# Attention phase of a transformer block: the logits are issued two tiles ahead of the turned weights, and four large elementwise sums move from GpSimd to VectorE

### What does this kernel compute?

```python
def _L0_attn_ref(x, ...):          # x: (8, 1024, 128), layer-normed
    xn = _rms(x, w_norm_in)
    route_in = xn.mean(axis=1)
    ...                            # routing probabilities, an ema scan: ssm_out
    q1, q2 = xn @ slr_wq1, xn @ slr_wq2
    k1, k2 = xn @ slr_wk1, xn @ slr_wk2
    v = xn @ slr_wv
    a1 = softmax(einsum('bqd,bkd->bqk', q1, k1) * sc)
    a2 = softmax(einsum('bqd,bkd->bqk', q2, k2) * sc)
    ctx = einsum('bqk,bkd->bqd', a1 - slr_lam * a2, v)
    mixed = ssm_out + (p_medium + p_full)[:, None, None] * (ctx @ slr_wo)
    ...
    out = concatenate([mixed, xn], axis=-1) @ mix_w
    out = residual + _rms(out, w_norm_out)
    ...                            # + 0.1 * context of the batch mean ("bus")

x = x + 0.5 * ffn(_layernorm(x))
x = x + attn(_layernorm(x))
x = x + 0.5 * ffn(_layernorm(x))
```

### Which lines change?

The order of the loops, a third buffer, and who makes the large sums.

- The logits of tile n+2 are issued ahead of the turning of tile n (before: those of n+1). The exponentials and their small companions get three buffers in place of two.
- ScalarE's order in a tile is: scale n+1, copy the turned weights of n, exponentials of n+2. Before it was: exponentials of n+1, copy of n, scale n+1.
- VectorE's order is: coefficients n+1, maxima of n+2, weighted sum n+1, then the copies out of PSUM and the step. Before it was: maxima n+1, coefficients n+1, a copy, weighted sum n+1, the step, a copy.
- Four sums of 128x1024 for each batch (two for the experts' results, one for Y, one for the output) go from GpSimd to VectorE. GpSimd keeps the roots.
- TensorE mixes ahead of the step rather than behind it, ScalarE's Y and xn are split in halves over four tiles, and the last statistics of a batch are taken seven tiles after its last sum.

```diff
@@ -950,7 +950,7 @@
         rsum = sb("rsum", [P, 2])
         ema_in = sb("ema_in", [P, SEQ])
         ssmT = sb("ssmT", [P, 3, SEQ])
-        Ex = sb("Ex", [P, 2, 2, SEQ])
+        Ex = sb("Ex", [P, 3, 2, SEQ])
         PT = sb("PT", [P, 2, TT, 2 * P])
         CT = sb("CT", [DH, 2, 2 * P])
         O = sb("O", [P, 2, TT, D])
@@ -962,8 +962,8 @@
         arow = sb("arow", [1, NL])
         arcn = sb("arcn", [1, 4])
         acol = sb("acol", [NL, 1])
-        nmax, esum = sb("nmax", [P, 2, 2]), sb("esum", [P, 2, 2])
-        rec, coef = sb("rec", [P, 2]), sb("coef", [P, 2, 2])
+        nmax, esum = sb("nmax", [P, 3, 2]), sb("esum", [P, 3, 2])
+        rec, coef = sb("rec", [P, 2]), sb("coef", [P, 3, 2])
         ss = sb("ss", [P, 2, TT])
         ms, rr = sb("ms", [P, TT]), sb("rr", [P, TT])
         busc = sb("busc", [P, 4])
@@ -1014,12 +1014,14 @@
                 rows = ytok[r * T:r * T + T, :].rearrange("(t p) d -> p t d", p=P)[:, b * TT:b * TT + TT, :]
                 sp.dma_start(yy[:, b % 2, r, :, :], rows).then_inc(yy_in[b % 2], 16)
 
-        def pool_sum(pool, b):
-            pool.wait_ge(yy_in[b % 2], 32 * (b // 2 + 1))
-            nc.gpsimd.tensor_tensor(yy[:, b % 2, 0, :, :], yy[:, b % 2, 0, :, :], yy[:, b % 2, 1, :, :],
+        def dve_sum(dve, b):
+            dve.wait_ge(yy_in[b % 2], 32 * (b // 2 + 1))
+            nc.vector.tensor_tensor(yy[:, b % 2, 0, :, :], yy[:, b % 2, 0, :, :], yy[:, b % 2, 1, :, :],
                                     ALU.add).then_inc(yy_done, 1)
-            pool.wait_ge(yy_done, b + 1)
-            nc.gpsimd.tensor_tensor(x_of(b), x_of(b), yy[:, b % 2, 0, :, :], ALU.add).then_inc(xc_done, 1)
+
+        def dve_add(dve, b):
+            dve.wait_ge(yy_done, b + 1)
+            nc.vector.tensor_tensor(x_of(b), x_of(b), yy[:, b % 2, 0, :, :], ALU.add).then_inc(xc_done, 1)
 
         def dve_st(dve, b):
             dve.wait_ge(xc_done, b + 1)
...
@@ -1047,6 +1049,8 @@
 
             q, var, mean = b % 2, stats[:, b * TT:b * TT + TT, 1], stats[:, b * TT:b * TT + TT, 0]
             pool.wait_ge(st_done, b + 1)
+            if b >= 1:
+                pool.wait_ge(roots_done, b)
             if b >= 2:
                 pool.wait_ge(xn_done, 2 * b - 2)
             link(nc.gpsimd.tensor_scalar(tmp[:, :], var, LN_EPS, None, ALU.add))
@@ -1058,28 +1062,28 @@
             link(nc.gpsimd.tensor_tensor(tmp[:, :], mean, rstd[:, q, :], ALU.mult))
             nc.gpsimd.tensor_scalar(nmr[:, q, :], tmp[:, :], -1.0, None, ALU.mult).then_inc(roots_done, 1)
 
-        def act_y(act, b):
-            act.wait_ge(roots_done, b + 1)
-            if b >= 1:
-                act.wait_ge(r1_ready, b)
-                act.wait_ge(xr_done, b)
-            for t in range(TT):
+        def act_y(act, b, h):
+            if h == 0:
+                act.wait_ge(roots_done, b + 1)
+                if b >= 1:
+                    act.wait_ge(r1_ready, b)
+                    act.wait_ge(xr_done, b)
+            for t in range(4 * h, 4 * h + 4):
                 i = nc.scalar.activation(Y[:, t, :], X[:, b * TT + t, :], ACT.Identity,
                                          scale=rstd[:, b % 2, t:t + 1], bias=nmr[:, b % 2, t:t + 1])
             i.then_inc(y_done, 1)
 
-        def act_xn(act, b):
-            act.wait_ge(y_done, b + 1)
-            if b >= 1:
+        def act_xn(act, b, h):
+            act.wait_ge(y_done, 2 * b + h + 1)
+            if h == 0 and b >= 1:
                 act.wait_ge(xT_ready, 2 * b)
-            for t in range(TT):
+            for t in range(4 * h, 4 * h + 4):
                 i = nc.scalar.activation(xn[:, t, :], Y[:, t, :], ACT.Copy, scale=rmsin[:, b % 2, t:t + 1])
-                if t % 4 == 3:
-                    i.then_inc(xn_done, 1)
-
-        def pool_xr(pool, b):
-            pool.wait_ge(y_done, b + 1)
-            nc.gpsimd.tensor_tensor(x_of(b), x_of(b), Y[:, :, :], ALU.add).then_inc(xr_done, 1)
+            i.then_inc(xn_done, 1)
+
+        def dve_xr(dve, b):
+            dve.wait_ge(y_done, 2 * b + 2)
+            nc.vector.tensor_tensor(x_of(b), x_of(b), Y[:, :, :], ALU.add).then_inc(xr_done, 1)
 
 
@@ -1251,40 +1255,40 @@
 
         def dve_max(dve, n, m):
             dve.wait_ge(s_ready[m], n + 1)
-            nc.vector.tensor_reduce(nmax[:, n % 2, m:m + 1], psE[:, m, :], AX.X, ALU.max, negate=True).then_inc(max_done[m], 1)
+            nc.vector.tensor_reduce(nmax[:, n % 3, m:m + 1], psE[:, m, :], AX.X, ALU.max, negate=True).then_inc(max_done[m], 1)
 
         def act_ex(act, n, m):
             act.wait_ge(max_done[m], n + 1)
-            if n >= 2:
-                act.wait_ge(pc_done, n - 1)
+            if n >= 3:
+                act.wait_ge(pc_done, n - 2)
                 if m == 1:
-                    act.wait_ge(pt_ready, n - 1)
-            nc.scalar.activation(Ex[:, n % 2, m, :], psE[:, m, :], ACT.Exp, bias=nmax[:, n % 2, m:m + 1],
-                                 accum_out=esum[:, n % 2, m:m + 1]).then_inc(ex_done[m], 1)
+                    act.wait_ge(pt_ready, n - 2)
+            nc.scalar.activation(Ex[:, n % 3, m, :], psE[:, m, :], ACT.Exp, bias=nmax[:, n % 3, m:m + 1],
+                                 accum_out=esum[:, n % 3, m:m + 1]).then_inc(ex_done[m], 1)
 
         def dve_coef(dve, n):
             dve.wait_ge(ex_done[0], n + 1)
             dve.wait_ge(ex_done[1], n + 1)
-            nc.vector.reciprocal(rec[:, :], esum[:, n % 2, :]).then_inc(rec_done, 1)
+            nc.vector.reciprocal(rec[:, :], esum[:, n % 3, :]).then_inc(rec_done, 1)
             dve.wait_ge(rec_done, n + 1)
             dve.wait_ge(pl_done, n // TT + 1)
-            nc.vector.tensor_tensor(coef[:, n % 2, :], rec[:, :], pl[:, n // TT % 2, :], ALU.mult).then_inc(coef_done, 1)
+            nc.vector.tensor_tensor(coef[:, n % 3, :], rec[:, :], pl[:, n // TT % 2, :], ALU.mult).then_inc(coef_done, 1)
 
         def act_scale(act, n):
             act.wait_ge(coef_done, n + 1)
-            nc.scalar.activation(Ex[:, n % 2, 0, :], Ex[:, n % 2, 0, :], ACT.Copy,
-                                 scale=coef[:, n % 2, 0:1]).then_inc(sc_done, 1)
+            nc.scalar.activation(Ex[:, n % 3, 0, :], Ex[:, n % 3, 0, :], ACT.Copy,
+                                 scale=coef[:, n % 3, 0:1]).then_inc(sc_done, 1)
 
         def dve_pc(dve, n):
             dve.wait_ge(sc_done, n + 1)
             dve.wait_ge(coef_done, n + 1)
-            nc.vector.scalar_tensor_tensor(out=Ex[:, n % 2, 1, :], in0=Ex[:, n % 2, 1, :], scalar=coef[:, n % 2, 1:2],
-                                           in1=Ex[:, n % 2, 0, :], op0=ALU.mult, op1=ALU.add).then_inc(pc_done, 1)
+            nc.vector.scalar_tensor_tensor(out=Ex[:, n % 3, 1, :], in0=Ex[:, n % 3, 1, :], scalar=coef[:, n % 3, 1:2],
+                                           in1=Ex[:, n % 3, 0, :], op0=ALU.mult, op1=ALU.add).then_inc(pc_done, 1)
 
         def pe_pt(pe, n):
             pe.wait_ge(pc_done, n + 1)
             for k in range(TT):
-                i = nc.tensor.transpose(psS[:, k // 4, tile_cols(k % 4)], Ex[:, n % 2, 1, tile_cols(k)], ident[:, :])
+                i = nc.tensor.transpose(psS[:, k // 4, tile_cols(k % 4)], Ex[:, n % 3, 1, tile_cols(k)], ident[:, :])
             i.then_inc(pt_ready, 1)
 
@@ -1390,10 +1394,10 @@
                 i = nc.vector.tensor_scalar(pubb[:, :], A["ones"][:, :], psM[:, 0:1], 0.1, ALU.mult, ALU.mult)
             i.then_inc(bus_done, 1)
 
-        def pool_x(pool, b):
-            pool.wait_ge(xr_done, b + 1)
-            pool.wait_ge(bus_ready, 4 * b + 1)
-            nc.gpsimd.tensor_tensor(O[:, b % 2, :, :], x_of(b), O[:, b % 2, :, :], ALU.add).then_inc(xa_done, 1)
+        def dve_xa(dve, b):
+            dve.wait_ge(xr_done, b + 1)
+            dve.wait_ge(bus_ready, 4 * b + 1)
+            nc.vector.tensor_tensor(O[:, b % 2, :, :], x_of(b), O[:, b % 2, :, :], ALU.add).then_inc(xa_done, 1)
 
         def dve_x(dve, b):
             dve.wait_ge(xa_done, b + 1)
@@ -1424,10 +1428,11 @@
                     psS_free(pe, 0, step - 1)
                 pe_step(pe, 0, step)
             pe_s(pe, 0)
+            pe_s(pe, 1)
             for n in range(NT):
                 b, t = n // TT, n % TT
-                if n + 1 < NT:
-                    pe_s(pe, n + 1)
+                if n + 2 < NT:
+                    pe_s(pe, n + 2)
                 if b + 1 < BATCH and 1 <= t <= STEPS:
                     psS_free(pe, b + 1, t - 1)
                 elif n >= 1:
@@ -1437,11 +1442,11 @@
                 pe_pt(pe, n)
                 if t % 2 == 0 and n >= 2:
                     pe_pv(pe, n // 2 - 1)
+                if t % 2 == 1 and n >= 3:
+                    pe_mix(pe, (n - 3) // 2)
                 if b + 1 < BATCH and t < STEPS:
                     pe.wait_ge(pt_done, n + 1)
                     pe_step(pe, b + 1, t)
-                if t % 2 == 1 and n >= 3:
-                    pe_mix(pe, (n - 3) // 2)
                 if b >= 1 and t in (4, 5, 6, 7):
```

(81 more changed lines are left out.)

### What did one profiled run look like?

The page is one execution under the profiler, slowest core; times in us unless marked ns, Lnnn a source line. Parts: engine busy times, 40 slices in busy tenths (PEclk is TensorE's granted clock), DMA queues, the critical chain, the costliest instruction groups (busy, mean ns, idle before and its releaser), DMA issues. The chain is left out here.

```text
span 1961.9 us, 22305 instructions
## 1 busy us (share of the span) xinstructions
PE 1435.5 (73%) x6294; PEld 1090.0 (56%) x6294; DVE 1158.0 (59%) x2924; ACT 980.8 (50%) x1971; POOL 723.2 (37%) x700
## 2 busy tenths in 40 slices
PE   2279998999525777776768687777416999899970
PEld 2257776777424555555546455554415777677750
DVE  7767885666324655565655555555545788566641
ACT  2246665777325454545463646445103666567650
POOL 2746776444441011111111110000175677634443
PEclk9999999999856767676766767677557999999995
DMA  9666667666130000000000000000016666676629
GB/s 309 252 227 197 218 214 239 227 225 226 41 102 22 0 22 0 22 1 22 1 1 1 1 1 0 1 1 1 6 46 223 191 215 218 234 239 223 227 80 257
DMA packets 109418, 232.04 MB, mean 118 GB/s; under 512 B 15792, under 2 KB 65776, under 8 KB 98288
## 3 DMA queue, kind: packets, MB, share of 16 engines
q1 hardware_dynamic: 90176, 192.85, 30.8%
q0 software_dynamic: 18176, 37.52, 5.4%
q10 hardware_dynamic: 944, 0.25, 0.1%
HBM read 171.51 MB, written 59.06 MB: 118 GB/s over the span
## 5 line engine op out<-in xcount | busy, mean ns | idle before, releaser
L563 POOL DMA_INDIRECT ytok<-ffn_ysb,ffn_rowid x312 | 312.7, 1002 | 325.4 <-ACT ffn_ysb L310 245.8
L508 DVE TENSOR_TENSOR ffn_hl<-ffn_h,ffn_hh 128x512 fp32r<-128x512 f32 x312 | 216.0, 692 | 166.1 <-ACT ffn_hh L296 163.3
L557 POOL DMA_INDIRECT xsort<-ffn_xnd,ffn_sidx x256 | 261.9, 1023 | 137.4 <-issue 77.1
L296 ACT ACTIVATE ffn_hh<-ffn_h 128x512 fp32r<-128x512 f32 x312 | 197.2, 632 | 226.2 <-DVE ffn_h L503 225.3
L503 DVE TENSOR_TENSOR ffn_h<-ffn_rg,ffn_psU 128x512 f32<-128x512 f32 x312 | 213.0, 683 | 75.9 <-PE ffn_psU L174 60.2
L289 ACT ACTIVATE ffn_rg<-ffn_psG 128x512 f32<-128x512 f32 x312 | 184.4, 591 | 78.1 <-PE ffn_psG L174 77.4
L1262 ACT ACTIVATE at_Ex<-at_psE,at_nmax 128x1024 f32<-128x1024 f32 x128 | 142.2, 1111 | 155.6 <-DVE at_nmax L1254 155.6
L1353 POOL TENSOR_TENSOR at_rr<-at_ms,a_half 128x8 f32<-128x8 f32 x8 | 13.3, 1661 | 415.4 <-DVE at_ms L1349 415.4
L1254 DVE TENSOR_REDUCE at_nmax<-at_psE 128x1 f32<-128x1024 f32 x128 | 150.2, 1214 | 24.2 <-PE at_psE L1248 24.2
L172 PE MATMUL ffn_psG<-ffn_xsh,ffn_W 128*128 128x512 f32 x312 | 140.5, 450 | 0.0
L244 PE MATMUL ffn_psY<-ffn_hh,ffn_W 128*128 128x512 f32 x312 | 129.8, 416 | 13.6 <-ACT ffn_yTs L302 13.3
(11 more groups left out here) (251 smaller groups left out, 2943.3 us busy)
## 6 DMA issues: line engine op xcount, KB each, us to landing
ffn_W<-wsplit SPq DMA_DIRECT2D x78, 1024.0 KB, 5.2
ffn_W<-wsplit SPq DMA_DIRECT2D x78, 512.0 KB, 3.8
ffn_xs<-xsort SPq DMA_DIRECT2D x78, 260.0 KB, 3.8
wsplit<-ffn_W SPq DMA_DIRECT2D x8, 1536.0 KB, 7.5
at_yy<-ytok SPq DMA_DIRECT2D x16, 512.0 KB, 5.4
ffn_ysb<-ytok SPq DMA_DIRECT2D x16, 512.0 KB, 6.6
ffn_ysb<-in_weights SPq DMA_DIRECT2D x8, 768.0 KB, 9.0
ytok<-ffn_ysb,ffn_rowid POOLq DMA_INDIRECT x312, 3.3
```

The lines of the kernel that those rows point to most:

```text
L296: nc.scalar.activation(hh[:, i % 2, f, :], h[:, n % 2, :], ACT.Copy).then_inc(hh_done, 1)
L508: nc.vector.tensor_tensor(hl[:, i % 2, f, :], h[:, n % 2, :], hh[:, i % 2, f, :].bitcast(F32), ALU.subtract).then_inc(hl_done, 1)
L557: pool.indirect_dma_start(xsort, bass.IndirectOffsetOnAxis(ap=sidx[:, t, r:r + 1], axis=0), xnd[:, ring(t), r, :], None).then_inc(scattere ...
L563: pool.indirect_dma_start(ytok, bass.IndirectOffsetOnAxis(ap=rowid[:, i, c:c + 1], axis=0), ysb[:, i % YR, c, :], None).then_inc(sent[i % ...
```

### How long did it take before?

| | before |
|---|---|
| median of 3 runs | 1963.36 us (1959.12 to 1966.65) |
| the profiled execution | 1963.61 us, span 1961.9 us |
| busy over the span: TensorE, VectorE, ScalarE, GpSimd | 1435.5, 1158.0, 980.8, 723.2 us |
| first and last issue of the attention's logits (line 1248) | 602.2 and 1364.1 us |

### What did the forecast say?

No engine is full; a chain through three engines in order bounds a tile. Gains of 75, 20, 10 and 4 us, less 10 given back, make 99 us: 1864 us, between 1810 and 1915 us.

### What happened to the run time?

The kernel now needs 10.3% less time.

The changed kernel takes 1762.32 us (1755.82 to 1764.83, 4 runs) against 1963.33 us before: ratio 0.8972, 95% interval 0.8942 to 0.9002, 201 us less.

What follows compares the result with a forecast made beforehand.

Steps and rivals of the forecast that it cites:

- VectorE's two waits of 86.8 and 50.2 us would nearly vanish: Attention loop, VectorE: with logits two tiles ahead, its 137 us of waits for exponentials and ScalarE's scaling should nearly vanish.
- 75 of TensorE's 100.2 us of waits for the copy and the weighted sum go, and 20 us of its other idle time: TensorE, 600 to 1400 us: 75 of 100.2 us of waits go, and another 20 of 111 us remaining idle time.
- The reason given for the copy: ScalarE's order: the copy comes right behind the scaling, so most of TensorE's 100.2 us of waits goes too.
- a higher clock would give 10 us: TensorE, 589 us computing at granted clock 0.70: shorter gaps raise the clock and save 10 us, called a guess.
- the added sums would give back 10 us: VectorE's queue: 32 large sums add 39 us, mostly in time set free; 10 us lost where they precede a maximum.
- the ends of the phase would get 4 us shorter: Start and end of the phase: GpSimd's chain gets about 4 us shorter as the sums move to VectorE.
- The danger that was named: VectorE's in-order queue delays next maxima: all 39 us on the path, only 20 us of waits gone, about 1982 us.

Runs made afterwards that it cites:

- run 33: Not a run number: 33 counts microseconds; the run meant is the kernel before with 364 extra matmuls ahead of TensorE's waits for the copy, 1931.21 us.

### Why was the prediction wrong in size and right in direction?

**The main cause.** The gain is made by the order of the loops: with the large sums put back on GpSimd and the order kept, the kernel took 1774.0 us, 190 of the 201 us. With the whole change made but ScalarE's copy left behind the exponentials the time was 1835.5 us, 128 us less than before (the sums' move made 3 us when it was made alone), and the copy's place gives the other 73 us. What makes the 128 us, the depth of two tiles, the scaling and VectorE's work in their new order, or TensorE's mixing moved ahead of its wait for the copy, no run separates. Nearly half of the shortening shows as shorter computing, the rest as shorter gaps: TensorE's idle time fell by 110.5 us, and its computing time by 91.5 us, since its mean granted clock rose from 0.69 to 0.83.

**That VectorE's two waits of 86.8 and 50.2 us would nearly vanish: right.** They are 3.1 and 1.2 us. The copy's move isn't needed for it: with the rest of the change and the copy behind the exponentials they are 1.3 and 2.1 us. That it is the depth of two tiles, as the prediction argued, fits this, but no run changed the depth alone.

**That 75 of TensorE's 100.2 us of waits for the copy and the weighted sum go, and 20 us of its other idle time: nearly right, 95 us forecast and 110.5 us measured.** The three waits went from 100.2 us to 5.2 us; with the others for the copy, a third large one of 22.9 us among them that the prediction had left to the other idle time, those for the copy went from 109.0 to 21.6 us. The reason given for the copy, its place right behind the scaling, is not all of it. The copy's place alone, one tile ahead, cut TensorE's two longest waits for it by 63 us and the kernel by only 33 us: VectorE's wait for exponentials grew from 86.8 to 157.1 us, and TensorE waited longer for VectorE instead, so that its idle time fell by 14 us only. On top of the rest of the change the same move gave 73 us. The two parts are worth more together (201 us) than apart (33 and 128 us); that each alone leaves the other's chain as the bound is read from the waits. TensorE's mixing, which the change puts ahead of the wait for the copy just where the longest of these waits stood, was not mentioned in the prediction, and its share was not measured.

**That a higher clock would give 10 us: the step that failed.** The term was put down as a guess, where TensorE computed 567.3 us in the loop at a mean of 0.69, between its levels of 0.5 and 1.0, in a phase whose gaps were about to close. It measured 91.5 us less computing: 81.5 us more than forecast, where the whole forecast fell 102 us short. That the clock is a cause and not a mere companion is shown by the kernel before with 364 useless matmuls in TensorE's gaps: the clock rose to 0.80, the loop's own matmuls took 55.9 us less, and the kernel 33 us less, although 54.1 us of computing were added. In that run 33 of the 55.9 us, some 60%, arrived at the end, so the clock's share of the 201 us can be put at 55 to 90 us (an estimate, from 0.6 x 91.5 us and the whole of it, which takes the two kernels to be alike in this); what the change would have given at a fixed clock was not tried. The Trainium skill, page "TensorE: Matmul & The Clock Gate", section "Part 1: The HAM clock gate", says that the default state is the throttled one and that activity releases it; the trace agrees, with 0.83 in the denser loop, 0.69 in the one with gaps and 0.80 once the gaps were filled.

**That the added sums would give back 10 us: wrong in sign, small in size.** The move is worth 12 us less time on top of the new order, and 3 us alone. The forecast added 39 us to VectorE's queue and left out what it would get back. While GpSimd summed, the coefficient of 128x2 elements took 2.26 us in place of 0.161 us and one weighted sum 2.29 us in place of about 1.28 us; over the phase the two operations took 109.6 us before and 92.2 us after. VectorE's busy time in the loop is no larger than it was, 422.6 us against 426.6 us; the 17 us are about half of the sums' own 34 us, and most of the rest is that neighbouring instructions overlap in the records when VectorE waits less. The row that says so in the profile before, a mean of 357 ns for an operation of 160 ns, was there to be read.
The Trainium skill, page "SBUF — State Buffer", section "SBUF: two separate sides", says that a VectorE operation with two SBUF inputs and a GpSimd operation that reads SBUF take a shared port pair as an exclusive lock for a whole instruction. The trace agrees: the two-input coefficient ends with GpSimd's sum, while the maximum, which has one input and reads it from PSUM, takes 1.19 to 1.23 us in all of its 128 instances, 15 of which ran beneath a sum.

**That the ends of the phase would get 4 us shorter: not seen.** The loop starts 2 us earlier, and from the last weighted sum to the end it is 592.2 us, where it was 591.7 us. The 2 us are no sign of the sums' move either: the kernel before with the copy's place alone changed starts its loop at 600.4 us.

**The danger that was named,** that VectorE's queue with the added sums delays the next maxima, did not carry the time: ScalarE now waits 103.3 us for the coefficients, where it waited 150.8 us for the maxima, and VectorE is idle 560 - 422.6 = 137 us of the loop. **The third buffer** is hardly needed: with two buffers the kernel took 1770.6 us, 8 us more by the medians and within the noise. The reason can be read in the order of the code: ScalarE's exponentials of n+2 stand behind a copy that itself waits until the buffer of n has been read.

### What carries over to other kernels?

When a chain of short operations runs through three engines, look at each engine's order for an operation that waits for something just fed, and put an independent one of the neighbouring tile there; change the engines together, since one engine's order alone can just move the wait (33 us here for the copy's place alone, 73 us for the same move on top of the rest). Where TensorE's mean granted clock lies between its two levels, a change that closes gaps can have a second term, the shorter computing time: read it from the mean clock and size it from TensorE's busy time rather than add a token. Before work is moved off GpSimd, compare the mean and the median of VectorE's short two-input operations; a mean of 357 ns over a median of 161 ns is time that VectorE can have back, though here the kernel became only 3 to 12 us faster by it.

### What did the runs show of the hardware that was not expected?

- Useless work can shorten a kernel: 364 more matmuls, 54.1 us of computing, raised the mean granted clock of the loop from 0.69 to 0.80 and cut the time by 1.6%.
- A GpSimd sum of 128x1024 (2.35 us) holds up a VectorE operation of 128x2 elements with two SBUF inputs from 0.161 to 2.26 us. In the runs without sums on GpSimd the longest is 0.163 us (order as before) and 0.204 us (the changed kernel).
- The same 128x1024 fp32 sum takes 2.36 us on GpSimd and 1.23 us on VectorE.
